# Value products of two key tiles together in every second group of up products, ahead of its scores

## The edit

In the experts, `values` no longer follows the scores of every group. In the groups with an odd number, the values of the two key tiles before it run one after the other, behind the up products and ahead of the scores; the groups with an even number have no values. The values of key tile 15 stay where they were. Nothing is added or taken out, and the first unit of attention is as before.

```diff
                 for ft in range(16):
                     up(e, ft, 0, "G", "t_g")
                     up(e, ft, 1, "P", "t_p")
+                    if ft % 2 == 1:
+                        for i in (ft - 2, ft - 1):
+                            if 0 <= i < len(kts):
+                                values(u, kts[i])
                     if ft < len(kts):
                         scores(u, kts[ft], 0)
                         scores(u, kts[ft], 1)
-                    if 0 < ft <= len(kts):
-                        values(u, kts[ft - 1])
                     if ft % 8 == 7:
                         up_rest(e, ft // 8)
                     if ft == 15 and len(kts) == 16:
                         values(u, 15)
```

## What the kernel has to compute

```python
def attn(h):                                   # D=1024, H=8, D_K=128, D_C=32, D_HR=32
    c_q, c_kv = h @ W_DQ + b_DQ, h @ W_DKV + b_DKV
    q = concat(heads(c_q @ W_UQ + b_UQ), heads(c_q @ W_QR + b_QR))
    k = concat(heads(c_kv @ W_UK + b_UK), broadcast(h @ W_KR + b_KR))
    a = softmax(q @ k.T / sqrt(D_K + D_HR))
    return (a @ heads(c_kv @ W_UV + b_UV)) @ W_O + b_O

def ffn(x):                                    # E=8, FF=2048, top 2
    gates = sinkhorn((x @ router_w.T + router_b) / temperature)
    vals, idx = top_k(gates, 2)
    out = [(relu(x @ wg[e]) * (x @ wp[e])) @ wo[e] for e in range(8)]
    return x + sum_k(vals_k / sum(vals) * out[idx_k])

x + attn(layernorm(x)) + ffn(layernorm(x))
```

## The kernel as it stood

| | before |
|---|---|
| time, median of 3 (range) | 1014.28 us (1013.49 to 1015.37) |
| the profiled execution | 1010.77 us |
| its span, slowest core | 1009.2 us (1005.0 to 1009.2 over the cores) |
| mean granted TensorE clock by core | 0.977 to 0.985 |
| TensorE busy | 969.2 us, 96% of the span |
| TensorE in the chain that ended last | 91% |
| ScalarE, VectorE busy | 378.1 us (37%), 360.4 us (36%) |
| exponentials, L1620, 256 of them | 247.3 us, 1.02 us each over the whole run |
| TensorE at the values (L774) waiting for the exponentials | 2.1 us in 5 waits, longest 0.5 us |
| TensorE at the scores (L725) waiting for the exponentials | 0.6 us in 2 waits |
| TensorE waiting for gathered token rows (L874) | 4.8 us in 2 waits, longest 4.2 us |

### Its profile

The page is one execution under the profiler, slowest core; times in us unless marked ns, Lnnn a source line. Parts: engine busy times, 40 slices in busy tenths (PEclk is TensorE's granted clock), DMA queues, the critical chain, the costliest instruction groups (busy, mean ns, idle before and its releaser), DMA issues.

```text
span 1009.2 us, 20049 instructions; the slowest of 8 cores (1005.0 to 1009.2 us)
## 1 busy us (share of the span) xinstructions
PE 969.2 (96%) x7857; PEld 413.4 (41%) x7857; DVE 360.4 (36%) x553; ACT 378.1 (37%) x461; POOL 222.4 (22%) x249
## 2 busy tenths in 40 slices
PE   5886999999999999999999999999999999999996
PEld 2533343443334433443334433443334433444442
DVE  5844323261116213261515341161514411163431
ACT  3867455205550354305451245405451255301110
POOL 5713211113111311213112302113111312111101
PEclk8898799999999999999999999999999999999998
DMA  8999999999899899898999899998999899698911
GB/s 260 302 162 300 191 166 229 154 185 155 146 190 138 176 170 182 173 194 187 228 167 181 185 224 199 193 189 186 224 166 187 184 176 174 125 193 193 222 60 68
DMA packets 77107, 186.40 MB, mean 185 GB/s; under 512 B 5551, under 2 KB 5807, under 8 KB 76975
## 3 DMA queue, kind: packets, MB, share of 16 engines
q0 software_dynamic: 65056, 146.58, 80.8%
q1 hardware_dynamic: 11952, 38.45, 11.4%
HBM read 250.31 MB, written 38.80 MB: 286 GB/s over the span
## 4 chain that ended last, share of the span: by engine, by line
PE 91%; DVE 3%; DMA 3%; issue 1%; ACT 1%; SPq 1%; POOL 0%; DVEq 0%; POOLq 0%; ACTq 0%
PE psum L898 45%; PE psum L931 22%; PE psum L774 6%; PE psum L725 6%; PE psum L908 3%; PE psum L874 2%; DMA s_ring<-x 2%; PE psum L946 1%; PE psum L784 1%; DMA s_moe<-xn_rows,s_lst 1%; PE psum L675 1%; DVE s_bst L1110 1%; PE psum L741 0%; PE psum L701 0%; PE psum L814 0%
## 5 line engine op out<-in xcount | busy, mean ns | idle before, releaser
L898 PE MATMUL psum<-s_xT,s_ring 128*128 128x512 bf16 x2048 | 463.9, 381 | 0.2 <-ACT s_Eb L1620 0.2
L1620 ACT ACTIVATE s_Eb<-psum 128x1024 bf16<-128x1024 f32 x256 | 247.3, 1024 | 171.1 <-PE psum L727 171.1
L898 PEld LDWEIGHTS psum<-s_xT,s_ring 128*128 128x128 bf16 x2048 | 192.6, 98 | 262.2 <-issue 45.6
L1469 DVE TENSOR_TENSOR s_moe<-s_rl,psum 128x512 bf16<-128x512 bf16 x128 | 88.0, 688 | 415.6 <-PE psum L898 415.6
L931 PE MATMUL psum<-s_ring,s_moe 128*128 128x512 bf16 x1024 | 227.4, 379 | 0.4 <-DVE s_yg L1385 0.4
L1649 ACT ACTIVATE s_rl<-psum 128x512 bf16<-128x512 f32 x128 | 76.5, 597 | 306.6 <-PE psum L898 305.8
L931 PEld LDWEIGHTS psum<-s_ring,s_moe 128*128 128x128 bf16 x1024 | 97.9, 98 | 116.8 <-issue 4.3
L725 PE MATMUL psum<-s_qt,s_P 64*32 64x512 bf16 x1024 | 82.9, 387 | 1.2 <-ACT s_Eb L1620 0.6
L727 PE MATMUL psum<-s_qt,s_kk 64*32 64x512 bf16 x1024 | 82.9, 387 | 0.0
L498 POOL DMA_INDIRECT y<-s_yg,s_lsts x32 | 31.6, 988 | 194.1 <-DVE s_yg L1385 194.1
L1385 DVE SCALAR_TENSOR_TENSOR s_yg<-psum,s_wl,s_yg 128x1024 f32<-128x1024 f32 x32 | 41.0, 1282 | 90.8 <-PE psum L931 90.1
(11 more groups left out here) (192 smaller groups left out, 591.5 us busy)
## 6 DMA issues: line engine op xcount, KB each, us to landing
s_ring<-wg POOLq DMA_DIRECT2D x32, 1024.0 KB, 19.8
s_ring<-wp POOLq DMA_DIRECT2D x32, 1024.0 KB, 30.4
s_ring<-wexp POOLq DMA_DIRECT2D x32, 1024.0 KB, 24.6
s_ring<-x SPq DMA_DIRECT2D x16, 512.0 KB, 16.3
y<-s_ring SPq DMA_DIRECT2D x16, 512.0 KB, 13.8
s_yg<-y SPq DMA_DIRECT2D x16, 512.0 KB, 14.3
y<-s_yg SPq DMA_DIRECT2D x16, 512.0 KB, 10.0
xn_rows<-s_moe SPq DMA_DIRECT2D x16, 256.0 KB, 11.0
```

The lines of the kernel that those rows point to most:

```text
L898: mm = t.matmul(bank(2 * k + i), wt[:, c % 4, (ft % 8) * 128:(ft % 8 + 1) * 128], S["xT"][:, c, 0:TC], start=(c == 0), stop=(c == 7))
L1469: v.tensor_tensor(hT[:, ft, 0:TC], S["rl"][:, n % 2, :], bank(2 * k + 1), ALU.mult).then_inc(m["v_h"], 1)
L1620: s.activation(out=S["Eb"][:, n2 % 4, :], in_=slot(WHERE[("S", n2)]), func=AF.Exp, scale=SC).then_inc(m["s_ex"], 1)
```

## On the chip

Run time stayed within half a per cent, up by 0.19%.

| | before | after |
|---|---|---|
| time, median of 12 | 1013.34 us | 1014.99 us |
| ratio, 95% interval | | 1.0019 (1.0011 to 1.0027) |
| the profiled execution | 1010.77 us | 1015.15 us |
| its span, slowest core | 1009.2 us | 1013.6 us |
| spans over the cores | 1005.0 to 1009.2 us | 1007.6 to 1013.6 us |

The kernel became slower by 0.19%, 1.9 us by the ratio (the medians differ by 1.7 us). Ratios are taken between fast executions only; two slow ones of the kernel before, of 1046 and 1157 us among the 16 that belong to the experiments, are in none. The profiled executions differ by more, since the slowest core differs; so the stages are compared over all eight cores. Between the first up product and the first down product of an expert the mean core spent 627.0 us before and 629.2 us after, summed over the experts.

A forecast was written before the change was run, and what follows sets the result against it. TensorE, busy 96% of the span, was taken to set the time by its own sequence; 36 fewer shape passages at 0.10 us save 3.6 us, gathers may return a few tenths: likeliest 1010.7 us, range 1008.9 to 1014.0.

The forecast's parts named there:

- TensorE sets the time, and only its own sequence counts: Whole kernel: TensorE busy 96% of the span, hardly waiting for the exponentials in the experts; the change removes no work.
- A change of matmul shape costs about 0.10 us, and 36 fewer make 3.6 us: Experts: 5 fewer shape passages in each of six experts, 6 in expert 0, saving 3.6 us.
- Nothing new should wait: Expert groups: exponentials of about 2 us end within next up products of 3.6 us; PSUM slots freed in the same order.
- The token gathers may take back a few tenths: Token gathers, with one wait of 4.2 us, might take back a few tenths of the saving.
- The strongest way to end slower: dearer passages into values and into the rest: Up products to values, scores to rest: 0.2 us dearer each, some 60, 12 us lost, about 1023 us; slower 0.07.
- The exponentials' 2 us: Expert groups: a group's exponentials take about 2 us, done before the values or next scores want them.
- the 0.55 us of values: Even groups: next up products come 0.55 us earlier, but their ReLU comes 1.8 us into them, when exponentials are done.
- the 3.6 us of up products: Expert groups: the next up products take 3.6 us, longer than the exponentials' about 2 us.

## Afterwards

### Why the prediction was wrong

Main cause: the values that were moved had been covering the time that VectorE and ScalarE need to read PSUM. Where other work that needs this reading follows the scores, TensorE now stands still: 6.5 us of waits against 4.4 us saved. With the change made only in the groups that nothing of the kind follows, the kernel took 1008.02 us where the one before took 1012.04, a ratio of 0.9959; with the change made only in the others 1017.22 us, 1.0059. Together that is +0.18%, and the whole change cost +0.19%.

- **TensorE sets the time, and only its own sequence counts.** Half right. It was busy 96% of the span and hardly waited, but that describes the order it had. The absence of waits was itself held up by the values: in group 6 of expert 3 the out projection started at 485.80 us, the very moment at which VectorE's product (484.86 + 0.69 us, then 0.25 us until TensorE goes on) allowed it. There was no slack before that start, though no wait was listed.
- **A change of matmul shape costs about 0.10 us, and 36 fewer make 3.6 us.** Right, and slightly small. A pair of groups that no other work follows fell from 9.32 to 9.20 us, 0.12 us for one passage; group 7, with one more, rose by 0.09 us more than an odd group that no other work follows. Without waits the groups would have saved 4.4 us: 0.72 us in expert 0, which has none of the new waits, and about 0.62 us in each of experts 1 to 6.
- **Nothing new should wait.** This is the step that failed. It looked at the next up products, the next scores and the paired values, and where no other work follows the scores these indeed do not wait. It left out the four kinds of other work: the values of tile 15, the out projections, the out weights and the bias. The values of tile 15 stood in the same place, but what covered its exponentials had gone: group 15 took 7.71 us, and 7.36 us with the exponentials cut to 512 of 1024 columns and VectorE's product to 256 of 512, so 0.35 us were lost in each of six experts, 2.1 us. The out projections, which take the slots of the scores and of the product, lost 0.38 us in group 5 and 0.55 us in group 6 of three experts, 2.8 us. The out weights and the bias of expert 2 lost 0.55 us three times, 1.65 us. Together 6.5 us of waits against 4.4 us saved: 2.1 us slower, where 1.9 (1.1 to 2.7) were measured.
- **The token gathers may take back a few tenths.** Not seen: the down stages with the gathers took 272.3 us before and 272.4 us after.
- **The strongest way to end slower: dearer passages into values and into the rest.** The wrong mechanism. Up products to values and scores to the rest show no extra cost beyond the 0.09 to 0.12 us of any passage, and with the same matmuls in the same order but the exponentials and VectorE's product cut to half their columns the kernel was faster than before, 0.9970 (0.9957 to 0.9983).
- **The range, 1008.9 to 1014.0 us, and 7% for slower.** The time came out 1 us above the range, not by bad luck but by waits left out. The exponentials' 2 us and the 0.55 us of values stood in the prediction itself, and the product's 0.69 us in the page before; the exponentials were compared only with the 3.6 us of up products, which not every group has right behind its scores, and the product with nothing.

What the order does by itself was measured with the values ahead of the scores in every group, one tile at a time: 1020.3 us, a ratio of 1.0099 (1.0066 to 1.0132). The order costs about 8 us by the lengths of the groups, and the pairing takes about 6 of them back. Pairing behind the scores was not tried: with a ring of four halves, the exponentials of the group overwrite the halves that the first of the two tiles is still in.

### What to carry to other kernels

Before work is moved away from a place on the engine that bounds the kernel, ask what ran under it on the other engines: add the reader's duration and the time until the bounding engine goes on, and compare the sum with what is left in that place, for every kind of work that can follow and not only for the regular one. A listed wait of zero can mean zero slack. If a change gains in regular groups and loses in a few special ones, make it in the regular ones only; here that turned +0.19% into -0.41%.

### What the runs showed of the hardware

- A wait in the list says less than the wait costs. In group 15 TensorE is shown idle for 0.16 us, but the group is 0.35 us longer than with the wait gone. In the kernel with the values of one tile ahead of the scores in every group, the two out projections of group 6 start 1.24 us apart (489.40 to 490.64 us) with 0.22 us of idle time shown; where nothing holds them, two take 1.72 us (485.80 to 487.52 us), 0.86 us each, so 0.38 us are lost. In group 10 of expert 2, before the change, 0.11 us were lost with nothing listed (a step of 0.34 us where one of the same shape takes 0.23). The likely reason, which no run here tests, is that the matmul's end, which is modelled, lies later than the start that the next could have had.
- TensorE went on 0.25 us after the end of the VectorE product that it waited for, in each of the two kernels where this wait was read.
- VectorE's product of two bf16 operands, one of them in PSUM, took 0.69 us for 512 columns and 0.42 us for 256: by these two points 0.27 us for 256 columns and 0.15 us that do not shrink.
